# A ternary feed-forward rewritten: an unrolled loop, inputs quantised two tiles ahead, down products two tiles behind, transposes by DMA

### What is the reference?

```python
def activation_quant(x, num_bits=8):
    qn, qp = -128, 127
    s = qp / jnp.clip(jnp.max(jnp.abs(x), axis=-1, keepdims=True), EPS, None)
    return jnp.clip(jnp.round(x * s), qn, qp) / s

def weight_quant(w):
    s = 1.0 / jnp.clip(jnp.mean(jnp.abs(w)), EPS, None)
    return jnp.clip(jnp.round(w * s), -1.0, 1.0) / s

def bit_linear(x, w):   # value of it; the gradients' terms are left out
    return jnp.einsum('bsh,oh->bso', activation_quant(x), weight_quant(w))

def _L0_ffn_ref(x, w_gate, w_up, w_down, ln_weight):
    h = jax.nn.silu(bit_linear(x, w_gate)) * bit_linear(x, w_up)
    h = rms_norm(h, ln_weight)
    return bit_linear(h, w_down)

# in the conditioning part, just ahead of it; tf comes from the time embedding
out = jax.nn.sigmoid(r) * (num / jnp.maximum(den, 1e-08)) * (0.8 + 0.2 * tf)

x = x + _L0_ffn_ref(_L0_cond_ref(x, ...), ...)
x = x + _L1_ffn_ref(_L1_cond_ref(x, ...), ...)
```

### What was edited?

`bitnet` is rewritten; no other function is touched. The hardware loop is written out. The front of a tile runs two tiles ahead of its chunks, the down products run two tiles behind, while the inner values are still quantised one tile behind. Both transposes are made by transposing DMAs that SP issues, and go from SBUF to SBUF; TensorE's transposes, their PSUM banks and ScalarE's copies of them are gone. The time gate no longer multiplies the tile (L828): it goes into the scale of the quantisation. Some 128x1 scales move from DVE to POOL. There are four hidden buffers in place of two, three PSUM banks for gate and up, two for down. ScalarE's rounding of the inner values and DVE's quantisation of them are done in two halves. In ScalarE's order the tanh of the tile ahead stands behind the first square; it stood ahead of the first silu.

The diff, cut to the new side; what it takes out is the body of `bitnet` printed above.

```diff
...
+        def ps(name, shape, dt):
+            return ctx.enter_context(nc.psum_tensor(name, shape, dt))
+        g = sb("f_gated", [P, 2, C], F32)
...
+        qT = sb("f_quant_T", [P, 3, CT, P], BF16)
+        fs = sb("f_scalars", [P, 3, 8], F32)
...
+        h3 = sb("hidden", [P, NCH - 1, 512], F32)
+        h = [h3[:, n, :] for n in range(NCH - 1)] + [S["logits"][:].rearrange("p i e -> p (i e)")]
...
+        bs = sb("b_scalars", [P, 3, 8], F32)
+        q2 = S["ratio"][0][:, 0:2, :].rearrange("p a c -> p (a c)").bitcast(BF16)
+        q2T = sb("b_quant_T", [P, 2, IT, P], BF16)
+        ps_gate = [ps(f"ps_gate{i}", [P, 512], F32) for i in range(3)]
+        ps_up = [ps(f"ps_up{i}", [P, 512], F32) for i in range(3)]
+        ps_y = [ps(f"ps_down{i}", [P, 512], F32) for i in range(2)]
...
+        qT_in = [sem(f"b_front_T_in{k}") for k in range(3)]
...
+        q2T_in = [sem(f"b_back_T_in{k}") for k in range(2)]
...
+        def front_here(eng, f):
+            eng.wait_ge(qT_in[f % 3], 16 * (f // 3 + 1))
+        def back_here(eng, j):
+            eng.wait_ge(q2T_in[j % 2], 16 * (j // 2 + 1))
+        def after(eng, signal, count):
+            if count > 0:
+                eng.wait_ge(signal, count)
...
+            def turn_front(f):
+                sp.wait_ge(q_done, f + 1)
+                after(sp, up_done, (f - 2) * NCH)
+                sp.dma_start_transpose(qT[:, f % 3, :, :], q[:, f % 2, :]).then_inc(qT_in[f % 3], 16)
+            def turn_back(j):
+                sp.wait_ge(q2_done, 2 * j + 2)
+                after(sp, down_done, j - 1)
+                sp.dma_start_transpose(q2T[:, j % 2, :, :], q2).then_inc(q2T_in[j % 2], 16)
+            turn_front(0)
+            turn_front(1)
+            for i in range(TILES + 1):
+                if i:
+                    turn_back(i - 1)
+                if i + 2 < TILES:
+                    turn_front(i + 2)
+            for f in range(TILES - 3, TILES):
+                front_here(sp, f)
+            for j in range(TILES - 2, TILES):
+                back_here(sp, j)
         @block.tensor
         def _(pe):
...
+            def chunk(i, n):
+                c = i * NCH + n
+                if n == 0:
+                    front_here(pe, i)
+                after(pe, silu_done, c - 2)
...
+                    last = nc.tensor.matmul(ps_gate[c % 3][:], qT[:, i % 3, k, :], S["wT"][0][:, k, n * 512:(n + 1) * 512],
+                                            start=(k == 0), stop=(k == CT - 1))
+                last.then_inc(gate_done, 1)
+                after(pe, h_done, c - 2)
+                for k in range(CT):
+                    last = nc.tensor.matmul(ps_up[c % 3][:], qT[:, i % 3, k, :], S["wT"][1][:, k, n * 512:(n + 1) * 512],
+                                            start=(k == 0), stop=(k == CT - 1))
+                last.then_inc(up_done, 1)
+            def down(j, half):
+                if half == 0:
+                    back_here(pe, j)
+                    after(pe, x_done, j - 1)
+                for k in range(half * IT // 2, (half + 1) * IT // 2):
+                    last = nc.tensor.matmul(ps_y[j % 2][:], q2T[:, j % 2, k, :], S["wT"][2][:, k, :], start=(k == 0), stop=(k == IT - 1))
+                if half:
+                    last.then_inc(down_done, 1)
+            for i in range(TILES + 2):
+                for n in range(NCH):
+                    if i < TILES:
+                        chunk(i, n)
+                    if i >= 2 and n < 2:
+                        down(i - 2, n)
...
         @block.scalar
         def _(act):
...
+            def front_tanh(f):
+                act.wait_ge(x_first if f < 2 else x_rest, 16)
+                after(act, q_done, f - 1)
+                nc.scalar.activation(g[:, f % 2, :], S["x"][:, f, :], ACT.Tanh, scale=0.5).then_inc(tanh, 1)
+            def front_round(f):
+                act.wait_ge(f_scale, f + 1)
+                nc.scalar.activation(g[:, f % 2, :], g[:, f % 2, :], ACT.Identity, scale=fs[:, f % 3, 3:4],
+                                     bias=S["round"][:, 0:1]).then_inc(f_rounded, 1)
+            def silu(i, n):
+                c = i * NCH + n
+                if n == 0:
+                    act.wait_ge(f_ready, 2 * i + 2)
+                act.wait_ge(gate_done, c + 1)
+                after(act, h_done, c - 1)
+                nc.scalar.activation(sg[:, n % 2, :], ps_gate[c % 3][:], ACT.Silu, scale=fs[:, i % 3, 4:5]).then_inc(silu_done, 1)
+            def square(i, n):
+                c = i * NCH + n
+                act.wait_ge(h_done, c + 1)
+                after(act, sq_done, c)
+                if n == 0:
+                    after(act, var_done, i - 1)
+                nc.scalar.activation(sqj[:], h[n], ACT.Square, accum_out=ss[:, i % 2, n:n + 1]).then_inc(sq_done, 1)
+            def back_round(j, half):
+                if half == 0:
+                    act.wait_ge(b_scale, j + 1)
+                v = hp[:, j % 2, half * INNER // 2:(half + 1) * INNER // 2]
+                nc.scalar.activation(v, v, ACT.Identity, scale=bs[:, j % 3, 6:7], bias=S["round"][:, 0:1]).then_inc(b_rounded, 1)
+            front_tanh(0)
+            front_tanh(1)
+            front_round(0)
+            front_round(1)
+            for i in range(TILES + 1):
+                if i < TILES:
+                    silu(i, 0)
+                    square(i, 0)
+                if i + 2 < TILES:
+                    front_tanh(i + 2)
+                if i:
+                    back_round(i - 1, 0)
+                if i < TILES:
+                    silu(i, 1)
+                if i:
+                    back_round(i - 1, 1)
+                if i < TILES:
+                    square(i, 1)
+                    silu(i, 2)
+                    square(i, 2)
+                if i + 2 < TILES:
+                    front_round(i + 2)
+                if i < TILES:
+                    silu(i, 3)
+                    square(i, 3)
...
         @block.gpsimd
         def _(pool):
...
+            def hidden_ln(i, n):
+                c = i * NCH + n
+                if n == 0:
+                    after(pool, q2_done, 2 * (i - 1))
+                pool.wait_ge(h_done, c + 1)
+                nc.gpsimd.tensor_tensor(hp[:, i % 2, n * 512:(n + 1) * 512], h[n],
+                                        S["ln"][:, n * 512:(n + 1) * 512], ALU.mult).then_inc(hp_done, 1)
+            def front_scales(f):
+                pool.wait_ge(f_floor, f + 1)
+                if f >= 3:
+                    pool.wait_ge(h_done, (f - 2) * NCH)
+                for k in range(2):
+                    nc.gpsimd.tensor_scalar(fs[:, f % 3, 4 + k:5 + k], fs[:, f % 3, 1:2], S["wscale"][:, k:k + 1], 1.0 / QP,
+                                            ALU.mult, ALU.mult).then_inc(f_ready, 1)
+            def rsqrt(i):
...
+                nc.gpsimd.tensor_tensor(bs[:, i % 3, 3:4], bs[:, i % 3, 2:3], S["mhalf"][:, 0:1], ALU.pow).then_inc(r_done, 1)
+            def out_scale(i):
+                pool.wait_ge(b_floor, i + 1)
+                nc.gpsimd.tensor_scalar(bs[:, i % 3, 7:8], bs[:, i % 3, 4:5], S["wscale"][:, 2:3], 1.0 / QP,
+                                        ALU.mult, ALU.mult).then_inc(b_ready, 1)
+            front_scales(0)
+            front_scales(1)
+            for i in range(TILES):
+                hidden_ln(i, 0)
+                if i:
+                    out_scale(i - 1)
+                hidden_ln(i, 1)
+                if i + 2 < TILES:
+                    front_scales(i + 2)
+                hidden_ln(i, 2)
+                hidden_ln(i, 3)
+                rsqrt(i)
+            out_scale(TILES - 1)
...
         @block.vector
         def _(dve):
...
+            count = [0]
+            def link(ins):
+                count[0] += 1
...
+                dve.wait_ge(chain, count[0])
+            def front_gate(f):
+                dve.wait_ge(tanh, f + 1)
+                link(nc.vector.scalar_tensor_tensor(out=g[:, f % 2, :], in0=g[:, f % 2, :], scalar=1.0, in1=S["ratio"][0][:, f, :],
+                                                    op0=ALU.add, op1=ALU.mult))
+            def front_scale(f):
+                s = fs[:, f % 3, :]
+                if f >= 3:
+                    dve.wait_ge(f_rounded, f - 2)
+                    dve.wait_ge(f_ready, 2 * f - 4)
+                link(nc.vector.tensor_reduce(s[:, 0:1], g[:, f % 2, :], AX.X, ALU.max, apply_absolute_value=True))
+                nc.vector.tensor_scalar(s[:, 1:2], s[:, 0:1], S["tfs"][:, f:f + 1], EPS, ALU.mult, ALU.max).then_inc(f_floor, 1)
+                dve.wait_ge(f_floor, f + 1)
+                link(nc.vector.reciprocal(s[:, 2:3], s[:, 1:2]))
+                nc.vector.tensor_scalar(s[:, 3:4], s[:, 2:3], S["tfs"][:, f:f + 1], QP, ALU.mult, ALU.mult).then_inc(f_scale, 1)
+            def front_quant(f):
+                dve.wait_ge(f_rounded, f + 1)
+                if f >= 2:
+                    front_here(dve, f - 2)
```

(176 more changed lines are left out.)

54 lines of the change are left out of this document (removed).

### What does the profiler show before the change?

The page is one execution under the profiler, slowest core; times in us unless marked ns, Lnnn a source line. Parts: engine busy times, 40 slices in busy tenths (PEclk is TensorE's granted clock), DMA queues, the critical chain, the costliest instruction groups (busy, mean ns, idle before and its releaser), DMA issues. The chain is left out here.

```text
span 1369.7 us, 27656 instructions
## 1 busy us (share of the span) xinstructions
PE 1028.3 (75%) x6293; PEld 823.2 (60%) x6294; DVE 853.7 (62%) x1729; ACT 674.5 (49%) x1229; POOL 507.1 (37%) x521
## 2 busy tenths in 40 slices
PE   5999892358888886760599998989998999988000
PEld 5988882323434444550588886878887787776000
DVE  6999993758888875664534635353645555451754
ACT  3766667737877773220534635354645545452000
POOL 3776672114444442765121211112211112110776
PEclk9999996569999996555699999999999999989555
DMA  2004004330000001111744526254554555433676
GB/s 64 32 6 149 2 1 154 123 123 1 1 0 0 0 1 39 47 47 57 218 134 135 191 94 203 79 188 134 173 164 151 183 163 179 148 126 111 187 229 205
DMA packets 104277, 145.21 MB, mean 106 GB/s; under 512 B 12096, under 2 KB 61248, under 8 KB 103584
## 3 DMA queue, kind: packets, MB, share of 16 engines
q1 hardware_dynamic: 79056, 85.55, 19.1%
q0 software_dynamic: 13648, 38.06, 9.7%
q10 hardware_dynamic: 11520, 20.98, 4.1%
HBM read 110.70 MB, written 33.85 MB: 106 GB/s over the span
## 5 line engine op out<-in xcount | busy, mean ns | idle before, releaser
L1416 POOL COPY e_index<-s_list 128x1 uint32 x81 | 26.4, 325 | 416.1 <-PE ps_rows_T L1440 409.0
L1561 DVE TENSOR_TENSOR e_rows_T_low<-ps_rows_T,e_rows_T_high 128x512 fp32r<-128x512 f32 x81 | 55.7, 688 | 142.2 <-ACT e_rows_T_high L1511 141.7
L803 POOL TENSOR_TENSOR hidden_ln<-hidden,s_ln 128x512 f32<-128x512 f32 x64 | 90.1, 1409 | 143.0 <-DVE hidden L851 143.0
L1534 ACT ACTIVATE e_out<-ps_e_out 128x512 f32<-128x512 f32 x80 | 47.5, 593 | 153.7 <-PE ps_e_out L1449 153.7
L1556 DVE TENSOR_TENSOR e_gate_up_low<-e_stage_gate_up,e_gate_up_high (+1 forms) x64 | 61.1, 954 | 96.5 <-ACT e_gate_up_high L1505 96.5
L1419 POOL DMA_INDIRECT e_rows<-rows,e_index x81 | 86.9, 1073 | 71.3 <-POOL e_index L1416 71.3
L1447 PE MATMUL ps_e_gate<-e_gate_up_high,e_rows_T_high 128*128 x320 | 111.0, 347 | 0.0
L1447 PE MATMUL ps_e_out<-e_down_high,e_hidden_T_high 128*128 (+1 forms) x240 | 104.5, 435 | 6.9 <-DVE e_hidden_T_low L1569 4.4
L1448 PE MATMUL ps_e_gate<-e_gate_up_low,e_rows_T_high 128*128 x320 | 103.7, 324 | 0.0
L1449 PE MATMUL ps_e_gate<-e_gate_up_high,e_rows_T_low 128*128 x320 | 103.5, 324 | 0.0
L1447 PE MATMUL ps_e_up<-e_gate_up_high,e_rows_T_high 128*128 x320 | 100.8, 315 | 0.0
(11 more groups left out here) (234 smaller groups left out, 3168.1 us busy)
## 6 DMA issues: line engine op xcount, KB each, us to landing
results<-e_out ACTq DMA_DIRECT2D x80, 256.0 KB, 2.0
e_stage_gate_up<-in_L_ffn_Wg SPq DMA_DIRECT2D x32, 384.0 KB, 4.7
e_stage_gate_up<-in_L_ffn_Wu SPq DMA_DIRECT2D x32, 384.0 KB, 5.5
e_stage_down<-in_L_ffn_Wd SPq DMA_DIRECT2D x32, 256.0 KB, 3.0
s_x<-in_L_ffn_w_gate SPq DMA_DIRECT2D x1, 4096.0 KB, 16.9
weight_stage<-in_L_ffn_w_up SPq DMA_DIRECT2D x1, 4096.0 KB, 13.6
s_x<-in_L_ffn_w_down SPq DMA_DIRECT2D x1, 4096.0 KB, 13.9
rows<-r_mixed SPq DMA_DIRECT2D x16, 256.0 KB, 2.0
```

What stands on the lines that cost most here:

```text
L803: nc.gpsimd.tensor_tensor(hp[:, par, n * 512:(n + 1) * 512], h[:, n % 2, :], S["ln"][:, n * 512:(n + 1) * 512], ALU.mult).then_inc(hp_done, 1)
L1561: nc.vector.tensor_tensor(xl[:, par, :], ps_x[:], xh[:, par, :].bitcast(F32), ALU.subtract).then_inc(xl_done, 1)
```

### What were the times without the change?

| what | before |
|---|---|
| time, median of 3 runs | 1370.57 us |
| profiled execution: own time, span | 1371.37 us, 1369.7 us |
| busy over the span: PE, DVE, ACT, POOL | 75%, 62%, 49%, 37% |
| end of the weight stage, about | 286 us |
| first and last start of `hidden` (L851), 64 of them | 299.3 and 511.8 us |
| last addition to `s_x` (L894) starts, takes | 527.05, 0.75 us |
| after 528 us | 841.7 us |
| granted TensorE clock 286-299, 299-512, 512-528 us | 0.50, 0.99, 0.79 |
| silu L744, mean | 674 ns |
| rounding the 2048 inner values on ACT, L764, mean | 2094 ns |
| copies of transposes on ACT, L755 and L737, mean | 1017 and 578 ns |
| chunk_max L856, mean | 679 ns |
| DMA in `bitnet` between 299 and 512 us | 1 GB/s |

### Faster or slower?

Run time went up by 0.56%.

The changed kernel takes 1378.53 us (median of 5 runs, 1375.95 to 1379.83), the kernel before 1370.53 us beside it (5 runs, 1368.78 to 1371.84). The ratio is 1.0056, with a 95% interval of 1.0041 to 1.0071: slower by 8.0 us. The profiled execution is the fastest of the five, 1375.95 us with a span of 1374.1.

The account below looks back on a forecast made before the run. DVE, with its waits, was taken to set the pace; +1 to +2 us in the steady steps and +3, +3, -4 us at the edges summed to +3.5 us, 1374 us, 8 times in 10 between 1356 and 1405 us.

Parts of the forecast that it names:

- the steps of the middle: The 14 steps in the steady state of the 286 to 528 us stage: forecast to bring +1 to +2 us.
- DVE sets the pace, with its waits: Stage from 286 to 528 us: over two steps DVE is busy 23.0 of 27 us, PE 22.8, ACT 21.0.
- 3.0 us saved, 3.2 us added: Per step on DVE: 3.0 us removed, about 3.2 us of waits and collisions added; step stays near 13.9 us.
- the gate's multiplication: DVE's multiplication by the time gate, 1.26 us per step, stretched by meeting a GpSimd operation of 1.65 us: taken away.
- the wait for a square: DVE's wait of 1.24 us per step for a square: taken away.
- some 0.4 us of scales: Scales taken away per step, forecast at some 0.5 us.
- the wait behind the tanh: DVE before the gate of the tile ahead: tanh behind the first square, two operations of 0.62 us and two handovers, 1.3 us idle.
- before the third and fourth hidden chunk: ACT's order silu, square, rounding, silu leaves DVE idle 0.3 us before the third hidden tile, about 1 us before the fourth.
- the front's quantisation on GpSimd's fourth product: The quantisation of the front falls on GpSimd's fourth product, as L828 did: 0.5 to 1 us added per step.
- At the edges +3, +3, -4: Before the first product +3 us; a transposing DMA in the tail +3 us; one step more without a front -4 us.
- The transpose has about 8 us before PE needs it: The back's 512 KB transpose; if it takes 12 us, each step grows some 4 us and the time goes to 1430 us.

### Why was the prediction right in sign and too small in size?

The forecast was 1374 us, 3.5 us slower, with a range of 1356 to 1405; measured were 1378.5 us, 8.0 slower. The sum had about +1.5 us in the steps of the middle and +2 at the edges; the trace has -1.3 and +7.8. The balance within a step was foreseen. That the whole came out slower was in part luck: with the middle as measured and the edges as forecast, the sum would have been under 1 us, and the forecast itself gave "slower" only about half a chance.

**The main cause.** The rewritten feed-forward stage removes some 3.0 us of DVE's time from each 13.8 us step and puts 3.0 us of waits and collisions in, so the step stays (13.70 us); and its start, first step and end cost 9.3 us more, of which the two shorter stretches in the middle give back 2.8. The stage is 6.5 us longer in the trace, the kernel 8.0 us longer by the medians. The largest single part is the start, +5.2 us: the first transposing DMA was issued behind 3.5 MB of input still being loaded and landed after 5.7 us, where the others take 2.4. With nothing changed but that load, issued after the first two transposes, the first hidden chunk came 3.4 of these 5.2 us earlier, and the kernel took 1372.6 us in place of 1378.5. The other 1.8 us of the start and the 2.1 at the end are read from the traces; no run put TensorE's transposes back to test them.

**"DVE sets the pace, with its waits": right.** Moving one operation in ScalarE's order and one in DVE's, both in the chain that DVE waits in, moved the step: 13.70 to 13.33 with the tanh earlier, to 13.29 with the front's quantisation earlier, to 12.92 with both, and then the kernel took 1366.1 us, faster than before. PE stood idle for the transposing DMA in all of them and did not hold the step.

**"3.0 us saved, 3.2 us added": right, term by term.** Saved: the gate's multiplication (1.4 us of DVE with its hand-over), the wait for a square (1.24), some 0.4 us of scales. Added: the wait behind the tanh, forecast 1.3 and measured 1.31; before the third and fourth hidden chunk 0.3 and 1, measured 0.17 and 0.82; the front's quantisation on GpSimd's fourth product, 0.5 to 1, measured 1.12 - 0.43 = 0.69. That makes 2.99 us. The step was forecast at 13.9 us, 0.2 too high, so the middle steps brought -1.3 us where +1 to +2 stood in the sum; 0.9 of the 1.3 is the one long step in the trace of the kernel before.

**"At the edges +3, +3, -4": this term of the sum was mis-sized, and it made the size of the result.** The start cost +5.2, not +3: the price of the first transpose was taken as if the DMA engines were free. Step 0 cost +2.0 and was not in the sum: it has no back to fill DVE's new waits, which came to 1.31, 0.77 and 1.48 us in it. With the tanh put back in front of the first silu this step took 11.70 us in place of 13.09, so 1.4 of the 2.0 were the tanh's place. The step without a front gave 1.5, not 4: DVE then waits 1.92 us for ScalarE's rounding and meets GpSimd in the second half of the inner quantisation (1.56 us for 0.68). The end cost +2.1, near the +3: the last transpose takes 4.3 us by DMA from the quantised tile to the product, 2.3 us by TensorE and ScalarE.

**"The transpose has about 8 us before PE needs it": too generous.** With every back transpose made twice, so that the needed one landed some 2.5 us later, five of thirteen steps grew, by 1.0 to 2.3 us, and the kernel took 1392.6 us. As the change stands, PE waits up to 3.7 us for it, and after five of these waits in steps 1 to 12 its products ran at the lower clock. One of them, after the wait of 3.73 us, lengthened a step, to 14.08 us: DVE's wait before the third hidden chunk grew from 0.17 to 0.55. The other long step, 13.95 us, has 0.30 us of idle DVE time before a 128x1 scale and no such wait; the same step is some 0.25 us longer than its neighbours in every run with the loop written out, and its cause stays open.

**Why removing work gave so little.** The 1.31 us wait behind the tanh went when the tanh was issued earlier, and a wait of 0.17 with it, but the step fell by 0.37 only: DVE then waited 0.35 us for a rounding by ScalarE, and a quantisation met GpSimd and took 1.56 us for 0.68. The same in the old kernel: with nothing but the time gate moved into the scales, DVE had 1.28 us less to do in a step and the step fell by 0.36 (1364.3 us). There the next operation of DVE waited 0.42 us for ScalarE and took 1.78 us for 1.23, since it now met GpSimd. The three engines hand each chunk around, and in the eight traces a TENSOR_SCALAR of DVE over a whole tile (the quantisations, and the old gate's multiplication) that began at least 0.02 us into GpSimd's product ended only after it, in all 130 such meetings between 280 and 560 us: some 0.28 us after it for 512 elements per partition, 0.55 for 1024, 1.08 for 2048.

That collision is plain in the changed kernel: GpSimd's product ran from 409.89 to 411.16 us, and the quantisation, begun at 410.32 and 0.43 us long by itself, ended at 411.44, 0.28 us after it. The Trainium skill, "SBUF — State Buffer", section "Who interferes with whom", says that VectorE in a two-port mode and GpSimd take a shared pair of ports in turn, and that the loser blocks for the whole instruction; by that rule the quantisation could only run after the product, and the trace agrees: what lies behind the product's end grows with the size of the operation, 0.28, 0.55 and 1.08 us, and not with how early it began.

### What carries over to other kernels?

Work taken off the engine that sets the pace is worth only what its hand-overs let through: here 1.28 us less work gave 0.36 us, and 1.31 us less waiting gave 0.37. Write down, for the chain of one step, who waits for whom after the change, and which TENSOR_SCALAR of VectorE over a whole tile will then fall on a GpSimd product; the reductions and the hidden chunks, which read PSUM, overlapped with these products here at their usual 0.68 and 0.75 us. And price the start and the end of a deeper pipeline by themselves: with 16 steps, 9 us at the edges outweigh 0.5 us a step, and a transposing DMA that the first product waits for belongs ahead of a bulk load, not behind it.

### What did the runs show of the hardware that was not expected?

- A transposing DMA from SBUF to SBUF lands 2.4 us after its issue for a tile of 128x512 bf16 and 4.3 us for 128x2048. With two of the larger kind back to back, the second landed 6.8 us after the first's issue: 2.5 us for 512 KB, or about 210 GB/s, and the DMA engines, busy throughout, moved 209 to 220 GB/s meanwhile (stretches of 2 and 3 us between 354 and 358 us of that run). The Trainium skill, "Advanced Engine Details and Errata", section "X-Bar Transpose (TRN2)", expects 350 to 400 GB/s per core; this case measured less.
- The meeting of VectorE and GpSimd costs whichever begins second. GpSimd's product takes 1.27 us by itself; begun 0.06 us into the front's quantisation, which kept its 0.43 us, it took 1.50 (kernel before), and begun 0.17 us into the second half of the inner quantisation, which kept its 0.68, it took 1.65 (changed kernel).
- The granted TensorE clock was 0.93 between 299 and 512 us, where it was 0.99 before. After 1.88 us of idle time eight products took 1.90 us; after 3.73 us of idle time they took 3.60 us, at a granted clock of 0.50 (410.4 to 414 us), which is the lower of the two levels, 1.2 in place of 2.4 GHz. The length of the idle time just before does not decide it alone: in the same trace they took 3.48 us after 3.12 us of idle time, and 1.90 us after 3.18. The lines (timeline of the changed kernel):

```profile
354.75 3.48 PE L701 MATMUL ps_down<-s_wT,b_quant_T 128*128 128x512 bf16 x8 [3.12 <-DMA b_quant_T<-s_ratio]
...
396.12 1.90 PE L701 MATMUL ps_down<-s_wT,b_quant_T 128*128 128x512 bf16 x8 [1.88 <-DMA b_quant_T<-s_ratio]
...
410.38 3.60 PE L701 MATMUL ps_down<-s_wT,b_quant_T 128*128 128x512 bf16 x8 [3.73 <-DMA b_quant_T<-s_ratio]
...
465.01 1.90 PE L701 MATMUL ps_down<-s_wT,b_quant_T 128*128 128x512 bf16 x8 [3.18 <-DMA b_quant_T<-s_ratio]
```
